# Attention scores on four row groups of the PE array at a time, with PSUM banks shared and the order of a slot changed

## The edit

- An image's scores are issued in one go on four row groups, into four PSUM banks instead of two; the sigmoid still takes two banks at a time.
- To free those banks, the transposes of the normalised queries and keys share the bank bT with the transposes of the rows, and the attention context shares one bank (bVC) with the value and the output product.
- The expansion of the query gates is done for both images at once (`expand_gates`), and copied once.
- PE's order within a slot is new: the output product comes right behind the first transposes, and both `project_qk`, `project_v(0)` and the second image's scores come ahead of the first collapse.
- The normalisation of the rows (x1) moves from DVE to ACT. ACT's order follows PE's.
- On DVE, `gate_collapse(a, 0)` comes behind the inverse square root and ahead of both `normalise` calls. `route` and `place` no longer run beside the inverse square root but beside the gates at the head of a slot, and `place` is held back to the next slot where that slot has no `route`.

```diff
-        bT, bQK0, bQK1, bV, bKT, bC = [pb(n) for n in ("bT", "bQK0", "bQK1", "bV", "bKT", "bC")]
-        bS = ctx.enter_context(nc.psum_tensor("bS", [P, 2, 512], F32))
+        bT, bQK0, bQK1, bVC = [pb(n) for n in ("bT", "bQK0", "bQK1", "bVC")]
+        bS = ctx.enter_context(nc.psum_tensor("bS", [P, 4, 512], F32))
         bQK = [bQK0, bQK1]
         xT_ps = bT[:, 0:PAIR * KC * N].rearrange("p (b k n) -> p b k n", b=PAIR, k=KC)
-        qkT_ps = bKT[:, 0:2 * KC * N].rearrange("p (c n) -> p c n", c=2 * KC)
+        qkT_ps = bT[:, 0:2 * KC * N].rearrange("p (c n) -> p c n", c=2 * KC)
...
-                def scores(pair, b, half):
+                def scores(pair, b):
...
-                    if late(n, 1) or half:
-                        pe.wait_ge(q["sig_ready"], 2 * n + half)
+                    if late(n, 1):
+                        pe.wait_ge(q["sig_ready"], 2 * n)
                     for c in range(KC):
                         for odd in range(2):
-                            for u in range(2):
-                                first = 2 * HD * (2 * half + u)
-                                rows = slice(first, first + HD * (1 + odd))
-                                mm = nc.tensor.matmul(bS[0:N, u, (2 * c + odd) * N:(2 * c + odd + 1) * N], qkT[rows, b, KC + c, :],
-                                                      (odd_qT if odd else qkT)[rows, b, c, :], start=True, stop=True)
+                            for g in range(4):
+                                rows = slice(2 * HD * g, 2 * HD * g + HD * (1 + odd))
+                                mm = nc.tensor.matmul(bS[0:N, g, (2 * c + odd) * N:(2 * c + odd + 1) * N], qkT[rows, b, KC + c, :],
+                                                      odd_qT[rows, c, :] if odd else qkT[rows, b, c, :], start=True, stop=True)
                                 if c == KC - 1 and odd:
                                     mm.then_inc(q["score_done"], 1)
...
+                def expand_gates():
+
+                    pe.wait_ge(q["gate_q_ready"], a + 1)
+                    pe.wait_ge(q["x1T_lo"], min(s, SLOTS))
+                    pe.wait_ge(q["qkT_ready"], 2 * a + 2)
+                    for b in range(PAIR):
+                        for kc in range(KC):
+                            mm = nc.tensor.matmul(xT_ps[:, b, kc, :], gate_q[0:N, b].rearrange("n h d -> n (h d)")[:, kc * P:(kc + 1) * P],
+                                                  m.ident_f[0:N, 0:N], start=True, stop=True, skip_group_check=True)
+                    mm.then_inc(q["gates_done"], 1)
...
                 def collapse(pair, b):
                     n = 2 * pair + b
                     if b == 0:
-                        pe.wait_ge(q["gate_q_ready"], pair + 1)
-                    if late(n, 1):
+                        pe.wait_ge(q["vgate_ready"], pair + 1)
+                        if has_p:
+                            pe.wait_ge(q["v_copied"], 2 * p + 2)
+                        elif has_o:
+                            pe.wait_ge(q["h2_ready"], o + 1)
+                    else:
                         pe.wait_ge(q["c_ready"], n)
-                    for kc in range(KC):
-                        mm = nc.tensor.matmul(bC[:, (2 + kc) * N:(3 + kc) * N], gate_q[0:N, b].rearrange("n h d -> n (h d)")[:, kc * P:(kc + 1) * P],
-                                              m.ident_f[0:N, 0:N], start=True, stop=True, skip_group_check=True)
-                    if b == 0:
-                        pe.wait_ge(q["vgate_ready"], pair + 1)
                     pe.wait_ge(q["sig_ready"], 2 * n + 2)
...
+                                mm = nc.tensor.matmul(bVC[32 * j:32 * j + 32, c * N:(c + 1) * N], v_pad[0:N, b, 4 * c + j, odd:odd + 2, :].rearrange("n x d -> n (x d)"),
...
                 if has_a:
                     turn(0)
-                if has_p:
-                    project_qk(0)
-                if ok(1, SLOTS):
-                    pe.wait_ge(q["x1_ready"], s)
-                    if ok(ROUTE + 1, SLOTS):
-                        pe.wait_ge(q["lg_read"], r)
-                    transposes(x1, q["x1T_done"])
+                if has_o:
+
+                    pe.wait_ge(q["v_copied"], 2 * min(p, SLOTS))
+                    pe.wait_ge(q["c_ready"], 2 * o + 2)
+                    nc.tensor.matmul(bVC[0:N, :], m.ones[:, 0:N], m.bias_rows[:, OUT_AT:BIASES].unsqueeze(1).to_broadcast([P, PAIR, D]), start=True, stop=False,
+                                     skip_group_check=True)
+                    for b in range(PAIR):
+                        mm = exact(bVC[0:N, b * D:(b + 1) * D], cT, b, m.w_out, slice(0, D), first=False)
+                    mm.then_inc(q["wo_done"], 1)
                 if has_a:
-                    scores(a, 0, 0)
+                    scores(a, 0)
...
-                if has_o:
...
                 if has_a:
-                    scores(a, 0, 1)
+                    turn(1)
+                if has_p:
+                    project_qk(0)
+                if ok(1, SLOTS):
+                    pe.wait_ge(q["x1_ready"], s)
+                    if has_a:
+                        pe.wait_ge(q["qkT_ready"], 2 * a + 2)
+                    elif late(s, 2):
+                        pe.wait_ge(q["x1T_lo"], s - 1)
+                    transposes(x1, q["x1T_done"])
                 if has_p:
                     project_qk(1)
+                    project_v(0)
                 if has_a:
-                    turn(1)
-                    collapse(a, 0)
-                    scores(a, 1, 0)
+                    scores(a, 1)
...
+                    expand_gates()
+                if has_p:
+                    project_v(1)
                 if has_r:
                     pe.wait_ge(q["x2_ready"], r + 1)
                     pe.wait_ge(q["x1T_lo"], min(s, SLOTS))
+                    if has_a:
+                        pe.wait_ge(q["cg_ready"], a + 1)
+                    elif late(r, 1):
+                        pe.wait_ge(q["lg_read"], r)
+                    transposes(rows_of_x2(r), q["x2T_done"])
+                if has_a:
+                    collapse(a, 0)
+                if has_r:
+                    pe.wait_ge(q["x2T_ready"], r + 1)
                     if late(r, 1):
                         pe.wait_ge(q["lg_read"], r)
-                    transposes(rows_of_x2(r), q["x2T_done"])
-                if has_p:
-                    project_v(0)
-                if has_a:
-                    scores(a, 1, 1)
-                if has_r:
-                    pe.wait_ge(q["x2T_ready"], r + 1)
                     for b in range(PAIR):
                         mm = exact(lg_ps[0:N, b * E:(b + 1) * E], x2T, b, m.w_gate, slice(0, E))
                     mm.then_inc(q["lg_done"], 1)
-                if has_p:
-                    project_v(1)
                 if has_a:
                     collapse(a, 1)
...
+                def keep_gates():
+
+                    act.wait_ge(q["gates_done"], a + 1)
+                    if late(a, 1):
+                        act.wait_ge(q["c_ready"], 2 * a)
+                    nc.scalar.copy(cg[:], xT_ps).then_inc(q["cg_ready"], 1)
...
+                def keep_x1(b):
+                    n = s - 1
+                    if b == 0:
+                        act.wait_ge(q["x1_shift_ready"], n + 1)
+                        if late(n, 1):
+                            act.wait_ge(q["x1T_done"], n)
+                    ins = nc.scalar.activation(x1[0:N, b], h[0:N, n % 2, b], ACT.Identity, bias=mv[0:N, 0, b, 0:1], scale=ln_scale[0:N, b:b + 1])
+                    if b == PAIR - 1:
+                        ins.then_inc(q["x1_ready"], 1)
...
-                if has_o:
-                    keep_gates(o, 1)
                 if has_a:
                     keep_turned(0)
+                if ok(1, SLOTS):
+                    keep_x1(0)
+                    keep_x1(1)
+                if has_a:
+                    resonance(a, 0, 0)
+                    keep_turned(1)
+                    resonance(a, 0, 1)
...
                 if has_p:
                     squares_of(0)
...
                     nc.scalar.copy(x1T[:, (s - 1) % 2, :, 0], xT_ps).then_inc(q["x1T_hi"], 1)
-                if has_a:
-                    resonance(a, 0, 0)
+                if has_p:
+                    squares_of(1)
                 if ok(OUT + 1, SLOTS):
                     keep_x2(0)
+                if has_p:
+                    keep_v(0)
+                if ok(OUT + 1, SLOTS):
                     keep_x2(1)
-                if ok(0, SLOTS):
-                    act.wait_ge(w_loaded[s % 2], 16 * (s // 2 + 1))
-                    nc.scalar.copy(m.w_ffn_hi[:, bass.ds(s, 1)].rearrange("p o c -> p (o c)"), w_stage[:, s % 2]).then_inc(q["w_hi_ready"], 1)
                 if has_a:
-                    resonance(a, 0, 1)
+                    resonance(a, 1, 0)
+                    keep_gates()
                 if has_p:
-                    squares_of(1)
-                if has_a:
```

(178 more changed lines are left out.)

56 lines of the change are left out of this document (10 added, 46 removed).

## The computation

```python
def _L0_attn_ref(x, ...):                       # x is layernorm(h)
    q = _l2norm(split_heads(x_norm @ Wq)); k = _l2norm(split_heads(x_norm @ Wk)); v = split_heads(x @ Wv)
    align = jnp.einsum('bhtd,bhsd->bhts', q, k)
    resonance = jax.nn.sigmoid((align - THRESH) * SHARP)
    gate_q = jnp.einsum('bhtd,d->bht', q, gq); gate_k = jnp.einsum('bhsd,d->bhs', k, gk)
    modulation = resonance * gate_q[..., :, None] * gate_k[..., None, :]
    collapse = jnp.einsum('bhts,bhsd->bhtd', modulation, v)
    return collapse.transpose(0, 2, 1, 3).reshape(B, T, D) @ Wo + bo

h = concat(tokens(x) , txt)
h = h + attn(layernorm(h))
h = h + moe_ffn(layernorm(h))                   # top 2 of 8 experts, gelu, ranks by running counts
```

## The kernel as it stood

| what | value |
|---|---|
| time, median of 3 runs | 1269.55 us (1265.14 to 1274.51) |
| profiled execution, its own time | 1266.23 us |
| its span in the profile | 1264.4 us |
| PE busy over the span | 1163.7 us (92%) |
| DVE busy over the span | 884.5 us (70%) |
| ACT busy over the span | 582.1 us (46%) |

### Its profile

How to read it: one execution, slowest core, us unless ns; L and a number is a source line. 1 busy time by engine, 2 the same in 40 slices (tenths; PEclk the granted TensorE clock), 3 DMA queues, 4 the chain that set the end, 5 groups by cost and what they waited for, 6 DMA issues and landing times.

```text
span 1264.4 us, 37849 instructions
## 1 busy us (share of the span) xinstructions
PE 1163.7 (92%) x12272; PEld 966.0 (76%) x12273; DVE 884.5 (70%) x3019; ACT 582.1 (46%) x1191; POOL 442.9 (35%) x354
## 2 busy tenths in 40 slices
PE   6479999999999999993399999999999999999886
PEld 5357777777777777773288888888888888888764
DVE  6768888898989898977355666655566655566553
ACT  4246666666666666651133333333333333333332
POOL 0000005060606060626344444544444544444432
PEclk9779999999999999995599999999999999999999
DMA  8312233343434243211123223233223223223221
GB/s 272 113 56 82 88 88 89 88 90 89 91 90 92 89 91 99 52 42 27 51 44 45 44 49 50 46 50 47 45 46 50 47 49 50 45 43 50 43 32 25
DMA packets 78793, 84.65 MB, mean 67 GB/s; under 512 B 25856, under 2 KB 68928, under 8 KB 78560
## 3 DMA queue, kind: packets, MB, share of 16 engines
q1 hardware_dynamic: 51856, 52.83, 15.3%
q0 software_dynamic: 25024, 28.79, 14.6%
q10 hardware_dynamic: 1808, 1.64, 0.4%
HBM read 52.76 MB, written 30.37 MB: 66 GB/s over the span
## 4 chain that ended last, share of the span: by engine, by line
PE 42%; issue 3%; DMA 3%; DVE 2%; ACT 1%; POOL 1%; POOLq 0%; ACTq 0%; DVEq 0%
PE bY L1246 21%; PE bH L1263 19%; PE bX L1230 2%; DMA x<-xln_rows,from_id 1%; DMA out_rows<-y,to_id 1%; DVE act_hi L1333 1%; ACT act_f L1286 1%; DVE y L1345 0%; DVE act_lo L1334 0%; POOL out_rows L1195 0%; POOL x L1204 0%; POOLq L1119 0%; DVEq L1160 0%; DVE xT L1327 0%; ACTq L1286 0%
## 5 line engine op out<-in xcount | busy, mean ns | idle before, releaser
L1286 ACT ACTIVATE act_f<-bH,b 128x256 f32<-128x256 f32 (+1 forms) x472 | 190.1, 454 | 391.4 <-PE bH L1263 381.3
L1263 PE MATMUL bH<-xT,w_ffn_hi 128*128 128x256 bf16 (+1 forms) x1888 | 301.7, 266 | 5.8 <-issue 4.0
L872 POOL DMA_INDIRECT table_rows<-entry,slot_i x128 | 152.2, 1189 | 414.2 <-issue 209.1
L1195 POOL DMA_INDIRECT out_rows<-y,to_id x109 | 180.5, 1656 | 290.9 <-DVE y L1345 125.3
L1263 PE MATMUL bH<-xT,w_ffn_lo 128*128 128x256 bf16 (+1 forms) x944 | 249.7, 266 | 0.0
L1246 PE MATMUL bY<-w_ffn_hi,act_hi 128*128 x872 | 238.2, 273 | 4.1 <-DVE act_lo L1334 2.8
L1246 PE MATMUL bY<-w_ffn_hi,act_lo 128*128 x872 | 237.7, 273 | 0.0
L1246 PE MATMUL bY<-w_ffn_lo,act_hi 128*128 x872 | 237.7, 273 | 0.0
L1333 DVE CAST act_hi<-act_f 128x512 bf16<-128x512 f32 (+1 forms) x236 | 95.3, 404 | 187.4 <-ACT act_f L1286 187.1
L1263 PEld LDWEIGHTS bH<-xT,w_ffn_hi 128*128 x1888 | 174.6, 98 | 33.5 <-issue 8.3
L1334 DVE TENSOR_TENSOR act_lo<-act_f,act_hi 128x512 bf16<-128x512 f32 (+1 forms) x236 | 153.8, 652 | 8.1
(11 more groups left out here) (211 smaller groups left out, 2019.1 us busy)
## 6 DMA issues: line engine op xcount, KB each, us to landing
w_stage<-in_w_ffn SPq DMA_DIRECT2D x32, 512.0 KB, 4.5
out_rows<-h SPq DMA_DIRECT2D x32, 204.0 KB
xln_rows<-x SPq DMA_DIRECT2D x32, 204.0 KB
h<-in_txt SPq DMA_DIRECT2D x32, 154.0 KB
h_again<-in_txt SPq DMA_DIRECT2D x32, 154.0 KB
pat<-in_patches SPq DMA_DIRECT2D x12, 384.0 KB, 5.2
table_rows<-entry,slot_i POOLq DMA_INDIRECT x128, 2.9
x<-xln_rows,from_id POOLq DMA_INDIRECT x109, 2.8
```

Source lines behind the costliest of these rows:

```text
L872: nc.gpsimd.indirect_dma_start(dram["table"], bass.IndirectOffsetOnAxis(ap=slot_i[0:N, b, i:i + 1], axis=0), entry[0:N, b, i, :], None).th ...
L1195: nc.gpsimd.indirect_dma_start(dram["out"], bass.IndirectOffsetOnAxis(ap=to_id[:, k % 2, h:h + 1], axis=0), y[:, k % 2, h], None, compute_ ...
L1263: mm = nc.tensor.matmul(bH[b][:, f * TILE:f * TILE + P * row_parts(u)], lhs, xT[:, at, p, kc, 0:P * row_parts(u)], start=i == 0, stop=i == ...
L1286: ins = nc.scalar.activation(act_f[:, 2 * b + f, cols], bH[b][:, f * TILE:f * TILE + P * row_parts(u)], ACT.Gelu, bias=m.b1[:, bass.ds(e * ...
```

## Measured

The edit cost 0.86% of the run time.

The changed kernel took 1284.2 us in the median of 19 runs (1275.3 to 1287.4), the kernel before 1274.2 us (1265.1 to 1280.9) beside it. The ratio is 1.0086, with a 95% interval of 1.0063 to 1.0109: slower by 0.9%. The profiled execution took 1287.4 us, its span is 1285.3 us, 20.9 us above the span before. Between the two profiles the whole difference arises ahead of the experts' tiles: their first product on PE starts 20.97 us later (640.38 us against 619.41 us). The two profiles show about twice the difference of the medians, since the profiled execution of the changed kernel is the longest of its 19 and that of the kernel before (1266.2 us) is near its shortest.

A forecast was written before the change was run, and what follows sets the result against it. VectorE was taken to become the limit of the attention slot, 14.8 us instead of 15.4. Saving 0.6 us in each of 31 slots gives 19 us, the experts' stage unchanged: 1250 us, range 1230 to 1275.

The forecast's parts named there:

- PE could run a slot in about 13.7 us: Attention stage, PE: four row groups cut its slot by 1.6 to 1.8 us from 15.4, to about 13.7 us.
- regular slot: Attention stage: a slot without routing, taken as 15.1 us from one first transpose to the next before the change.
- The average with routing: Attention stage: slots with routing included were taken to average 15.4 us before the change.
- With its full clock: Attention stage, PE: counted as 99.5% busy at its full 2.4 GHz in the kernel before.
- VectorE becomes the limit: Attention stage: VectorE, 13.6 us busy of 15.4 us, would set the slot at about 14.6 us, 14.8 with new waits.
- 0.2 us of new waits: VectorE's slot: waits the change adds, raising its estimate from about 14.6 to 14.8 us.
- it only moves: PE's slot: output product, like gate expansion and projections, changes place only; no time was charged for it.
- The rival: Attention stage: shared banks chain parallel work, 0.5 us longer slots, 1285 us; no own chance, slower by over 1% had 0.16.
- The loss of cover for the square root's gaps: VectorE's slot: perhaps 0.5 us of gaps, as routing and placing stop filling them and residual steps wait for one another.
- the gain of four row groups: PE's scores: four halves of 0.89 us become two issues of about 0.9 to 1.0 us, saving 1.6 to 1.8 us a slot.

## Looking back

### Why the prediction was wrong

**The measured outcome and its cause.** Faster by 1.5% was forecast (1250 us), slower by 0.9% was measured (1284 us). The main cause is TensorE's clock. The attention stage works in slots, one pair of images each, and the change leaves PE two waits of about 0.5 us each at the end of every slot. Behind them the granted clock fell to half, from 2.4 to 1.2 GHz, in 19 of 27 slots, and the output product that stands there took about 3 us instead of 1.89 us. With 24 useless small products a slot that kept PE at work in these waits, and nothing else changed, the kernel took 1258.3 us, 0.9946 of the kernel before instead of 1.0086. Forecast was a ratio of 0.985: the clock made up 1.4 of the 2.4 points that were missed, and the rest is a loop through VectorE that was priced too low. The Trainium skill, in TensorE: Matmul & The Clock Gate, section "Part 1: The HAM clock gate", describes a hardware monitor that halves PE's clock depending on how busy PE has recently been; the 0.50 granted behind the waits agrees.

**"PE could run a slot in about 13.7 us": right.** An image's scores cost 0.91 us on four row groups, where its two halves cost 0.89 us each. Where the small products, with two rounds of the inverse square root instead of three, held PE to 99.7% busy, the regular slot was 15.09 us, of which 1.29 us were those products: 13.8 us of real work. The regular slot that this comes down from was 15.44 us, not 15.1 us: the prediction had read it from one slot near the end. The average with routing was 15.58 us, not 15.4 us.

**"With its full clock": the step that failed.** The prediction took the granted clock of 1.00 over from a kernel in which PE hardly ever stopped (99.5% busy). It had itself worked out that VectorE would need 14.8 us for a slot in which PE has work for 13.7. The difference is idle time on PE, about 1 us a slot, and the sum gave it no price. It cost more than its own length: slots in which the output product kept its 1.89 us took 15.31 us, the others 16.76 us. With the small products the mean slot fell from 16.33 to 15.43 us, so the clock cost 0.9 us a slot in the profiled execution, which is the changed kernel's longest; by the ratios it cost 1.4% of the kernel's time.

**"VectorE becomes the limit", at 14.8 us a slot: the right engine, and a second step that failed.** Two rounds of the inverse square root instead of three take 0.8 us of dependent small steps off VectorE's chain and nothing off PE; with that alone the changed kernel took 1232.8 us, ratio 0.9756. So this chain is what PE waits for. But the prediction added up VectorE's own work, with 0.2 us of new waits, and said of the output product that it only moves. Between 200 and 400 us VectorE waited 1.7 us a slot in the changed kernel (20.7 us in 12 slots), most of all for the squares of the projected rows. The moved output product and the scores now stand on PE ahead of the projection, so in one slot these squares began 7.6 us behind the first transposes with the halved clock, and 5.9 us in one of the kernel with 6 small products ahead of each wait, where they had begun 2.1 us behind them. The limit is a loop through PE, ScalarE and VectorE, with the output product in it, and not VectorE's work. No run put the output product back alone, so its share stays open. In all, the average slot was 15.36 us with 6 small products ahead of each wait and 15.43 us with 12, where 14.8 us was forecast: only 0.2 us below the 15.58 us before. With the clock kept up in this way the change brought 0.5% (0.9946 and 0.9953), not 1.5%.

**The rival, 0.5 us more in each slot and 1285 us: its time was hit, in part by luck, and its mechanism only in part.** It said that the shared banks turn parallel work into a chain, with the second context behind the first one's gating behind the inverse square root. PE does wait there, about 0.5 us a slot. But with the gating moved back inside the square root the kernel took 1311.7 us: the wait only joined the next one, for the normalised rows, to one of about 1.3 us, and the clock fell in 25 of 27 slots. What lengthened the slot beyond the 15.58 us before, to 16.33 us, was the clock: with the small products and the same chain it was 15.43 us.

**The loss of cover for the square root's gaps: wrong sign.** The prediction charged the change about 0.5 us of gaps a slot, in part because routing and placing no longer stand beside the ten steps. With routing and placing put back there, the kernel took 1292.4 us (ratio 1.0231), and every fourth slot took 18.4 to 18.7 us. Their own length, there on the chain that PE waits for, costs more than the filled gaps bring.

**Where the gain of four row groups went.** In this order it was worse than nothing: with the same products issued on two row groups at a time the kernel took 1268.9 us (ratio 1.0038), faster than with four. Less work on PE meant longer waits, and longer waits a slower clock. The Trainium skill, in TensorEngine Tiling (Array Packing), section "Theoretical Speedup", gives up to four times for dimensions of 32 or less; the traces agree that four groups overlap, at less than that (an image's scores took 0.91 us on four, 1.35 us on two in one go, and 1.78 us on two in two halves). It brings time only where PE sets the pace: with the small products in both kernels, four groups instead of two took the regular slot from 15.89 to 15.09 us.

One thing more stays open. One slot near the end, the first whose placing isn't held back because the next slot routes, took 19.83 us, against about 15.7 us before. It is 2.2 to 4.5 us above the regular slot in every run with the new place of routing. In the changed kernel placing stands in it between the residual steps on VectorE, behind a wait of 2.95 us for the ranks; no run isolated this.

### What to carry to other kernels

When a change takes work off PE and another engine's chain then sets the pace, price the idle time that PE gains, and look at what stands behind it: two waits of half a microsecond in front of a long product can cost more than they last. The granted clock of a kernel without idle time isn't the clock of its successor. Shorten the chain that ends the waits first (three small dependent steps were worth 3.3% here, 0.9756 against 1.0086), and only then the engine that waits; that a removed wait just joins the next one is seen in the next wait's length.

### What the runs showed of the hardware that was not expected

- The clock fell to half with PE 93.7% busy over 100 us. Two waits of mostly 0.4 to 0.7 us, with 0.9 us of work between them, were enough in 19 slots of 27. With one wait of about 0.5 us and the other nearly gone it fell in 2 of 27, with a single one of about 1.3 us in 25 of 27.
- With nearly the same waits a slot can keep its clock or lose it: waits of 0.43 and 0.46 us left the product at 1.89 us, and waits of 0.39 and 0.46 us 32 us earlier were followed by one of 3.55 us:

```profile
359.61 0.91 PE L683 MATMUL bVC<-sig,v_pad 102*32 102x102 f32 x32 [0.39 <-DVE cT L1000]
360.98 0.54 PE L640 MATMUL bT<-consts,qn 102*128 102x102 f32 x4 [0.46 <-DVE logits L1150]
361.36 0.45 PE L712 MATMUL bVC<-bias_rows,ones 128*102 128x512 bf16 x1
361.60 3.55 PE L609 MATMUL bVC<-w_out,cT 128*102 128x256 f32 x8
```
